# Four PSUM banks and two sets of weights for the first group's attention

**Trace summary.** The page is one execution under the profiler, slowest core; times in us unless marked ns, Lnnn a source line. Parts: engine busy times, 40 slices in busy tenths (PEclk is TensorE's granted clock), DMA queues, the critical chain, the costliest instruction groups (busy, mean ns, idle before and its releaser), DMA issues.

```text
span 781.8 us, 13022 instructions
## 1 busy us (share of the span) xinstructions
PE 674.6 (86%) x4642; PEld 464.8 (59%) x4642; DVE 572.5 (73%) x1158; ACT 397.6 (51%) x668; POOL 296.5 (38%) x388
## 2 busy tenths in 40 slices
PE   5777599879789999799599997898799989859984
PEld 3566468768446774478265775586358647725542
DVE  3676776763577869975798759976763897479994
ACT  2485385254576443536865523655862352475521
POOL 4133113120055684542345945522414341234432
PEclk9967689879799999999899989999999999989996
DMA  6152302000000000000000000000000000000000
GB/s 212 41 200 96 123 26 82 15 14 2 1 13 3 13 15 1 0 15 2 21 15 15 0 1 1 2 2 2 21 1 1 1 1 1 1 21 0 1 1 20
DMA packets 8943, 19.60 MB, mean 25 GB/s; under 512 B 2057, under 2 KB 4777, under 8 KB 8113
## 3 DMA queue, kind: packets, MB, share of 16 engines
q1 hardware_dynamic: 7152, 15.63, 5.7%
q10 hardware_dynamic: 1728, 3.15, 1.4%
HBM read 17.20 MB, written 1.57 MB: 24 GB/s over the span
## 4 chain that ended last, share of the span: by engine, by line
PE 59%; DVE 22%; issue 10%; ACT 5%; POOL 3%; DMA 1%; DVEq 0%; SPq 0%; POOLq 0%
PE ps L856 6%; PE ps L860 5%; PE ps L859 5%; PE ps L857 5%; PE ps L858 5%; DVE scan_arena L1642 5%; PE ps L1165 4%; DVE ps L1632 3%; PE ps L1117 3%; PE ps L1092 3%; PE ps L1079 3%; PE ps L1108 3%; PE ps L950 2%; PE ps L937 2%; PE ps L962 2%
## 5 line engine op out<-in xcount | busy, mean ns | idle before, releaser
L562 POOL TENSOR_TENSOR scan_arena<-scan_arena,s_x 128x512 f32<-128x512 f32 x96 | 121.8, 1269 | 122.3 <-ACT scan_arena L779 122.2
L1642 DVE TENSOR_TENSOR_SCAN scan_arena<-scan_arena,ps 128x512 f32<-128x512 f32 x96 | 116.9, 1218 | 2.7
L769 ACT ACTIVATE scan_arena<-s_dt,a_all 128x512 f32<-128x512 f32 x96 | 68.6, 718 | 91.2 <-DVE scan_arena L1642 90.8
L1632 DVE SCALAR_TENSOR_TENSOR ps<-ps,ra_all,scan_arena 128x512 f32<-128x512 f32 x96 | 72.3, 753 | 29.2 <-PE ps L860 17.5
L856 PE MATMUL ps<-x_h,sw_h 128*128 128x512 f16 x192 | 76.4, 398 | 19.0 <-DVE scan_arena L1642 11.3
L857 PE MATMUL ps<-x_l,sw_h 128*128 128x512 f16 x192 | 76.0, 396 | 0.0
L858 PE MATMUL ps<-x_h,sw_l 128*128 128x512 f16 x192 | 75.4, 393 | 0.0
L859 PE MATMUL ps<-x_d,sw_d 128*128 128x512 f16 x192 | 74.8, 390 | 0.0
L860 PE MATMUL ps<-x_e,sw_d 128*128 128x512 f16 x192 | 74.8, 390 | 0.0
L554 POOL TENSOR_TENSOR scan_arena<-scan_arena 128x512 f32<-128x512 f32 x44 | 55.9, 1270 | 49.6 <-DVE scan_arena L1650 49.5
L1650 DVE SCALAR_TENSOR_TENSOR scan_arena<-ps,scan_arena 128x512 f32<-128x512 f32 x96 | 65.9, 687 | 8.7 <-PE ps L860 6.9
(11 more groups left out here) (297 smaller groups left out, 1793.1 us busy)
## 6 DMA issues: line engine op xcount, KB each, us to landing
scan_arena<-in_w_scan_dram SPq DMA_DIRECT2D x5, 1280.0 KB
x_raw<-in_x_t_dram ACTq DMA_DIRECT2D x12, 256.0 KB, 2.7
scan_arena<-in_w_exp_dram SPq DMA_DIRECT2D x3, 768.0 KB
w<-in_w_dram SPq DMA_DIRECT2D x1, 1728.0 KB
out_dram<-scan_arena SPq DMA_DIRECT2D x8, 192.0 KB, 1.9
scan_arena<-in_w_att_dram SPq DMA_DIRECT2D x1, 1152.0 KB
scan_arena<-in_w_att_dram SPq DMA_DIRECT2D x1, 576.0 KB
s_dt<-in_x_t_dram SPq DMA_DIRECT2D x2, 256.0 KB, 5.9
```

Of the source, the lines that this page charges most:

```text
L562: tt(s_w[:, i % NW, :], s_w[:, i % NW, :], s_x[:, i // N1, :], ALU.mult).then_inc(s_wxs.sem, 1)
L769: act(s_a[:, i % NA_, :], s_dt[:, i // N1, :], ACT.Exp, scale=a_all[:, i:i + 1]).then_inc(s_as.sem, 1)
L1632: stt(out=scan_in(g, i), in0=o, scalar=ra_all[:, i:i + 1], in1=w, op0=ALU.mult, op1=ALU.mult).then_inc(s_bx.sem, 1)
L1642: e.tensor_tensor_scan(s_h[:, i % NH, :], s_a[:, i % NA_, :], scan_in(g, i), 0.0, ALU.mult, ALU.add).then_inc(s_hs.sem, 1)
```

**Timings so far.**

| what | value |
|---|---|
| time, median of 3 runs (lowest, highest) | 783.69 us (780.88, 784.09) |
| the profiled execution's own time | 783.59 us |
| its span in the trace | 781.8 us |
| PE (TensorE matmul) busy | 674.6 us, 86% |
| DVE (VectorE) busy | 572.5 us, 73% |
| ACT (ScalarE) busy | 397.6 us, 51% |
| POOL (GpSimd) busy | 296.5 us, 38% |
| mean granted TensorE clock | 0.921 |

**Reference program.**

```python
h = _L0_tok_ref(x, ...)                      # windowed attention, queries max-pooled: 256 -> 128 tokens
h = h + _L0_attn_ref(_layernorm(h), ...)     # attention by random features
h = h + _L0_ffn_ref(_layernorm(h), ...)      # three experts, one chosen for each sequence
h = h + _L1_attn_ref(_layernorm(h), ...)     # selective scan, 16 states a channel
h = h + _L1_ffn_ref(_layernorm(h), ...)      # 192 -> 128 -> 192 -> 192, then a layer norm

# _L0_tok_ref, the part that the change touches (12 heads of 16, two windows)
qkv = (x @ Wqkv + bqkv).reshape(b, n1, nw, 3, HEADS, HEAD_DIM).transpose(3, 0, 4, 2, 1, 5)
q, k, v = (qkv[0], qkv[1], qkv[2])
q = jnp.max(q.reshape(b, HEADS, nw, Q_STRIDE, n1 // Q_STRIDE, HEAD_DIM), axis=3)
attn = jax.nn.softmax(jnp.einsum('bhwqd,bhwkd->bhwqk', q * scale, k), axis=-1)
o = jnp.einsum('bhwqk,bhwkd->bhwqd', attn, v)
return o.transpose(0, 2, 3, 1, 4).reshape(b, nw * nq, DIM_OUT) @ Wproj + bproj
```

**Change tried.** The first group (`g == 0`) from its second sequence on (`b > 0`) takes banks 1, 2, 6 and 7 in turn, and every odd sequence puts its weights in a second place, `t_p2`, in an area of `arena` that the attention did not use. TensorE issues the next sequence's scores of chunks 0 and 1 ahead of this sequence's weighted values, and those of chunk 2 right behind them; VectorE takes maximum and subtraction of chunks 0 and 1 ahead of this sequence's reciprocal. The waits for the split expert weights go from the start of `middle` to the first expert product, the place where the experts' biases land goes from `arena` to the part of `h` of groups 2 and 3, and `ORDER` is another on all four engines, for the whole kernel.

```diff
+        def four_banks(g, b):
+            return g == 0 and b > 0
+        t_p2 = arena[:, (4 + HP) * GT:(4 + HP) * GT + W * HP * P].rearrange("p (n q) -> p n q", q=P)
+        def weights_of(g, b, c):
+            t = t_p2 if four_banks(g, b) and b % 2 else t_p
+            return t[:, 4 * c:4 * c + 4, :]
...
-        S_BANK = (1, 2, 1)
-        T_BANK = (2, 1, 2)
+        S_BANK, S_ODD, S_EVEN = (1, 2, 1), (6, 7, 1), (1, 2, 6)
+        T_BANK, T_ODD, T_EVEN = (2, 1, 2), (2, 6, 7), (7, 1, 2)
...
# scores_in_halves (TensorE)
-                if b:
+                if four_banks(g, b):
+                    if b == 1:
+                        e.wait_ge(c_bcs, 3)
+                    else:
+                        wait(e, t_sub, g, 3 * b)
+                        wait(e, t_ptl, g, 3 * b - 2)
+                elif b:
                     wait(e, t_ptl, g, 3 * b)
...
# scores_of_rest (TensorE)
-                wait(e, t_sub, g, 3 * b + 1)
+                if four_banks(g, b):
+                    wait(e, t_ptl, g, 3 * b - 1)
+                else:
+                    wait(e, t_sub, g, 3 * b + 1)
...
# weights_transposed (TensorE)
                 wait(e, t_exp, g, 3 * b + c + 1)
-                if c < 2:
+                if four_banks(g, b):
+                    if c:
+                        wait(e, t_sub, g, 3 * b + c)
+                    else:
+                        wait(e, t_ptl, g, 3 * b)
+                elif c < 2:
                     wait(e, t_sub, g, 3 * b + c + 2)
...
# attention (TensorE)
                 for b in range(GB):
-                    yield from scores_in_halves(g, b)
+                    if not four_banks(g, b):
+                        yield from scores_in_halves(g, b)
                     if b:
                         yield from out_transposed(g, b - 1)
-                    yield from scores_of_rest(g, b)
+                    if not four_banks(g, b):
+                        yield from scores_of_rest(g, b)
...
                     if b + 1 < GB:
                         yield from values(g, b + 1)
+                    if b + 1 < GB and four_banks(g, b + 1):
+                        yield from scores_in_halves(g, b + 1)
                     yield from weighted_values(g, b)
+                    if b + 1 < GB and four_banks(g, b + 1):
+                        yield from scores_of_rest(g, b + 1)
...
# middle (TensorE)
                 if g == 0:
-                    for c in range(1, 2 + E):
-                        e.wait_ge(c_lo[c], 3 if c > 1 else 2)
-                        e.wait_ge(c_hi[c], 5 if c > 1 else 2)
+                    e.wait_ge(c_lo[1], 2)
+                    e.wait_ge(c_hi[1], 2)
...
+                yield
+                if g == 0:
+                    for c in range(2, 2 + E):
+                        e.wait_ge(c_lo[c], 3)
+                        e.wait_ge(c_hi[c], 5)
                 yield from up(0)
...
# less_max (VectorE)
-                    if b:
+                    if four_banks(g, b):
+                        if b > 1:
+                            wait(e, t_ops, g, b - 1)
+                    elif b:
                         wait(e, t_ops, g, b)
...
# attention (VectorE)
                         yield from values_lo(g, b + 1)
+                    if b + 1 < GB and four_banks(g, b + 1):
+                        yield from less_max(b + 1, 0)
+                        yield from less_max(b + 1, 1)
                     yield
                     wait(e, t_ops, g, b + 1)
```

More of the change, by code:

```diff
@@ L167, in tower @@
         t_p = sb("t_p", [P, W * HP, P])
-        t_pt = [t_p[:, 4 * c:4 * c + 4, :].rearrange("p a b -> p (a b)").bitcast(fp16) for c in range(3)]
         t_o, t_ot = sb("t_o", [P, W * HP, D]), sb("t_ot", [HP * D, 2, W, NQ])
@@ L173, in tower, with weights_hl @@
         arena = sb("arena", [P, (6 + HP) * GT + 2 * H * M + KV + 2 * GB * H])
+        def four_banks(g, b):
[4 more added lines that the diff above has]
+            return t[:, 4 * c:4 * c + 4, :]
+        def weights_hl(g, b, c):
+            return weights_of(g, b, c).rearrange("p a b -> p (a b)").bitcast(fp16)
         p_f, p_qp, p_kp, p_kv3, p_n, p_r = carve(arena, [
@@ L190, in tower @@
         stage, = carve(scan_arena, [(P, 2, 2, STG)])
-        rows, fwoT_a, fwoT_r, fw2_a, fw2_r, tbv_b, fb2_a, fb2_r, fb2_ab, fb2_rb, b_stage, featrow = carve(arena, [
-            (1, ROWS, C), (P, C), (CR, C), (P, I), (CR, I), (HP * D, 2, P), (P, 1), (CR, 1), (P, P), (CR, P), (P, 2, F), (P, M)])
+        rows, fwoT_a, fwoT_r, fw2_a, fw2_r, tbv_b, fb2_a, fb2_r, fb2_ab, fb2_rb, featrow = carve(arena, [
+            (1, ROWS, C), (P, C), (CR, C), (P, I), (CR, I), (HP * D, 2, P), (P, 1), (CR, 1), (P, P), (CR, P), (P, M)])
+        b_stage = [h[:, n, :, :].rearrange("p a b -> p (a b)") for n in (2, 3)]
         k_xa, k_xr, f_h, k_xn = carve(scan_arena, [(P, GT), (CR, GT), (I, GT), (P, GB, C)])
@@ L255, in tower, with s_bank, t_bank @@
         CHUNKS = [[(w, 2 * c + j) for w in range(W) for j in range(2)] for c in range(3)]
-        S_BANK = (1, 2, 1)
-        T_BANK = (2, 1, 2)
+        S_BANK, S_ODD, S_EVEN = (1, 2, 1), (6, 7, 1), (1, 2, 6)
+        T_BANK, T_ODD, T_EVEN = (2, 1, 2), (2, 6, 7), (7, 1, 2)
+        def s_bank(g, b, c):
+            return ((S_ODD if b % 2 else S_EVEN) if four_banks(g, b) else S_BANK)[c]
+        def t_bank(g, b, c):
+            return ((T_ODD if b % 2 else T_EVEN) if four_banks(g, b) else T_BANK)[c]
         ROT = (5, 3, 4)
@@ L287, in tower @@
             'POOL': (
-                'A21 M3 A7 M A2 M A2 M3 A6 M4 S2 M A2 S5 A3 S4 A S5 A M A S3 M A2 S8 A S3 A2 S10 M3 S8 A3 S A S2 M2 S3 M3 '
-                'S2 A3 S4 A4 S10 A M A S5 M S13 A S A M2 S M S8 A2 S5 M2 S3 M3 S6 M S2 M S5 M S3 M2 S9 M2 S29'
+                'A21 M3 A7 M2 A4 M3 A6 M4 S2 A2 M S2 A S3 A S2 A4 S A S3 M2 S9 A S4 A S2 A S2 A S9 M3 S6 A2 S3 A S3 A M2 S3 '
+                'M3 S2 A5 S8 A2 S A2 S15 M2 S2 A S7 A M S M2 S8 A2 S5 M2 S3 M2 S M S8 M2 S4 M S4 M2 S7 M2 S30'
             ),
             'ACT': (
[6 rows of a table removed]
[6 rows of a table added]
             ),
             'PE': (
[8 rows of a table removed]
[8 rows of a table added]
             ),
             'DVE': (
[10 rows of a table removed]
[10 rows of a table added]
             ),
@@ L385, in load_chunk @@
                     for r in (64, 96):
-                        e.dma_start(b_stage[r:r + 1, c % 2, :], b_exp[c - 2:c - 1, :]).then_inc(d_stage[c % 2], 16)
+                        e.dma_start(b_stage[c % 2][r:r + 1, :], b_exp[c - 2:c - 1, :]).then_inc(d_stage[c % 2], 16)
             def load_x(b):
@@ L613, in split_chunk @@
                     for p in (64, 96):
-                        act(w1_e[p:p + 1, r], b_stage[p:p + 1, c % 2, :], ACT.Copy, scale=scale).then_inc(c_hi[c], 1)
+                        act(w1_e[p:p + 1, r], b_stage[c % 2][p:p + 1, :], ACT.Copy, scale=scale).then_inc(c_hi[c], 1)
             def evac_qk(g, b, rest):
@@ L654, in exp_chunk @@
                     wait(e, t_sub, g, 3 * b + c + 1)
-                    act(t_p[:, 4 * c:4 * c + 4, :], t_p[:, 4 * c:4 * c + 4, :], ACT.Exp, scale=D ** -0.5).then_inc(t_exp.sem, 1)
+                    act(weights_of(g, b, c), weights_of(g, b, c), ACT.Exp, scale=D ** -0.5).then_inc(t_exp.sem, 1)
                 def load_x(n):
@@ L666, in keep_transposed @@
                     wait(e, t_pT, g, 3 * b + c + 1)
-                    act(t_pt[c][:, 0:GT], bank(T_BANK[c]), ACT.Copy).then_inc(t_pth.sem, 1)
+                    act(weights_hl(g, b, c)[:, 0:GT], bank(t_bank(g, b, c)), ACT.Copy).then_inc(t_pth.sem, 1)
                 yield
@@ L936, in scores_in_halves @@
                         r = slice(64 * c, 64 * c + 64)
-                        last = mm(bank(S_BANK[c], P, P * k, P * k + P), t_qm[r, w, 2 * (j % 2):2 * (j % 2) + 2, :], t_ka[r, w, :],
+                        last = mm(bank(s_bank(g, b, c), P, P * k, P * k + P), t_qm[r, w, 2 * (j % 2):2 * (j % 2) + 2, :], t_ka[r, w, :],
                                   start=True, stop=True)
@@ L947, in scores_of_rest @@
                     e.wait_ge(c_pad, 3)
-                wait(e, t_sub, g, 3 * b + 1)
+                if four_banks(g, b):
+                    wait(e, t_ptl, g, 3 * b - 1)
+                else:
+                    wait(e, t_sub, g, 3 * b + 1)
                 for k, (w, j) in enumerate(CHUNKS[2]):
-                    last = mm(bank(S_BANK[2], P, P * k, P * k + P), t_qmr[:, w, 2 * j - 8:2 * j - 6, :], t_kr[:, w, :], start=True,
+                    last = mm(bank(s_bank(g, b, 2), P, P * k, P * k + P), t_qmr[:, w, 2 * j - 8:2 * j - 6, :], t_kr[:, w, :], start=True,
                               stop=True)
@@ L961, in weights_transposed @@
                 for k in range(4):
-                    last = tr(bank(T_BANK[c], P, P * k, P * k + P), t_p[:, 4 * c + k, :], ident[:, :])
+                    last = tr(bank(t_bank(g, b, c), P, P * k, P * k + P), weights_of(g, b, c)[:, k, :], ident[:, :])
                 last.then_inc(t_pT.sem, 1)
```

(21 more changed lines are left out.)

**Outcome.** Slower: a run takes 1.3% more time than it did.

| | before | after |
|---|---|---|
| time, median of 4 runs (lowest to highest) | 782.29 us (777.54 to 784.09) | 792.65 us (787.80 to 794.78) |
| ratio, 95% interval | | 1.0134 [1.0099, 1.0168] |
| span of the profiled execution | 781.8 us | 792.2 us |
| PE busy, DVE busy | 674.6, 572.5 us | 683.1, 571.7 us |
| mean granted TensorE clock | 0.921 | 0.921 |

The account below looks back on a forecast made before the run. It took the engine-to-engine chain through one sequence as the bound from some 25 to 92 us; 10.4 - 4.2 + 3 + 1.5 = 10.7 us saved, less 2 us, gave 8.7 us and 775 us, between 768 and 783.

Parts of the forecast that it names:

- waits from engine to engine, not a full engine, bound the first group's attention: From some 25 to 92 us nothing is full; the chain from engine to engine through one sequence bounds it.
- such a gain moves later work forward: TensorE is full from 100 us on, so time saved ahead of that is worth itself at the end.
- the three passages between sequences: First group's attention: scores of chunks 0 and 1, maximum and subtraction run beside values and weighted values, saving 10.4 us.
- 4.2 come back: VectorE's two maxima and two subtractions ahead of the reciprocal, 2.8 us, half hidden, return 4.2 us over three passages.
- 3 us more for the scores of chunk 2: Chunk-2 scores beside reciprocal and normalisation hide about 1 us of each 2.05, 3 us more saved.
- The half that I had let the weighted values hide: Ahead of the reciprocal, weighted values hide about half of VectorE's 2.8 us of maxima and subtractions.
- the splits of loaded weights would move behind the attention: Scan-weight splits of 1.40 and 1.49 us leave the attention's chain for later VectorE room; half counted, 1.5 us saved.
- a reserve of 2 us: Taken off the saving because the whole kernel's new order may lose or win a few us anywhere.
- The case named for slower: Splits pushed into the first group's middle, where TensorE is full, and worse mixing of later groups: 789 us; slower 0.10.
- The moved waits for expert weights: Later waits for expert weights gain nothing by themselves; they only allow the later splits.

**Why the prediction was wrong.**

The prediction was 775 us, 768 to 783, faster. The kernel took 792.65 us against 782.29, slower by 1.3% [1.0%, 1.7%]. The main cause is the new order of the engines' work, which the diff replaces for the whole kernel beside the banks. With the old order put back and the rest of the change kept the kernel took 781.48 us, 0.12% less than before (interval -0.27% to +0.03%); with the new order and the banks turned off it took 796.18 us, 1.6% more.

**That waits from engine to engine, not a full engine, bound the first group's attention: right.** VectorE is busy 7.09 and TensorE 7.14 of 10 us at 50 to 60 us after, and under the new order the first group's stretch from its first output `h` to its last fell from 41.1 us without banks to 36.4 us with them. That such a gain moves later work forward held up to the last handover: with banks, the first group's last `h` came 5.0 us earlier and the last group's 5.5, but the first product with `pairmask` behind it 3.9. TensorE was not full from 100 us on, as I had read off one stretch of 10 us: before the change it was busy 12.39 of 20 us at 150 to 170 us.

**That the three passages between sequences would give 10.4 us, of which 4.2 come back, and 3 us more for the scores of chunk 2, 9.2 us net: oversized.** The first group's last `h` came 5.0 us earlier by the banks under the new order, and under the old one 0.8 us (91.3 against 92.1). I had misread the chain: I counted the scores of chunks 0 and 1 (2.06 us) in every passage, but before they stand in it once, at 75.60 us, and those of chunk 2 twice, at 48.31 and 64.15. And what comes back was too small: with banks and the old order the time from reciprocal to `h` fell by 8.3 us over three sequences, but the maxima and subtractions that VectorE now takes first cost 7.4 us ahead of the reciprocals, not 4.2. The half that I had let the weighted values hide was right for the third passage of the changed kernel: of the 2.65 us from the first maximum to the reciprocal, the last 1.4 lie behind the last product of the weighted values:

```profile
78.43 0.18 PE L1012 MATMUL ps<-t_vh,t_p 128*128 128x33 f16 x1
```

Under the old order splits had already filled that time in the first two passages (in the first, 1.44 and 0.96 us), so there the maxima and subtractions came on top whole. A third and fourth bank help an operation to start early only if its engine can take it early for nothing.

**That the splits of loaded weights would move behind the attention, "where VectorE has room", and give 1.5 us: the step that failed.** I took it from a busy share, 6.84 of 10 us, and did not follow the splits to their new places. The two scan splits that stood in the chain at 82.34 and 84.97 us did leave it, but forward, to 69.60 and 71.71. Others moved as well, and these cost. The splits of the attention weights stood at 18.48 and 19.80 us, in time that VectorE had free; now they stand in the chain of the first sequence, between a maximum and its subtraction. On ScalarE a pair that ran at 105.48 us outside the chain now stands in it, between two squares of the middle (L726). The chain after:

```profile
31.89 0.04 DVE t_mx L1499
...
32.50 1.35 DVE aw_l L1400
33.88 1.36 DVE aw_d L1403
35.27 0.04 DVE t_p L1507
...
109.36 0.59 ACT arena L726
109.98 1.27 ACT sw_h L623
111.25 1.16 ACT sw_d L624
112.43 0.60 ACT arena L726
```

With nothing but the splits moved to their new places, in the old mixing of all other work and with the banks, the kernel took 790.16 us instead of 781.48; its first sequence ended 2.9 us later and its first middle took 3.7 us longer. In the changed kernel the first sequence is 2.7 us later than before, and its first middle takes 110.9 us instead of 104.0, of which the splits are one part and the mixing another.

The Trainium skill says in "PSUM — Partial Sum Buffer", section "Engine vs sequencer instructions", that the queues of ScalarE, VectorE and GpSimd are strictly first in, first out. The traces agree: with the new order from the last handover on, the 0.16 us operation `ln_ve` of VectorE, ready at 551.6 us, started at 554.40 behind one that waited.

Putting the splits back within the new order did not help: 799.18 us; four of them, 6.0 us, then stood in the chain in front of work of group 1. So what the places of the splits cost can't be parted cleanly from the mixing of attention and middle around them. Both together, the order up to the end of the first group's middle, cost 6.1 us (787.62 against 781.48).

**That the rest of the new order could be left at a reserve of 2 us: the second miss.** From the handover to the last group on, the new order alone cost 4.6 us (786.10 against 781.48 us), all of it before 597 us: from the last attention's output to the first product with `pairmask` (the end of the handover) it took 46.2 us instead of 40.9. Scan products of group 2 went ahead of the last group's middle. They got 10 us ahead by tile 7 of 24, and then tile 11 was 3.4 us behind: it came behind that middle, and no other group was left to fill in. Whether the late layer norm or the early scan products cost more was not tested.

**The case named for slower came in part**, for 789 us: splits in the first group's middle and a worse mixing of the later groups. The splits also cost in the first sequence, ahead of the middle, and of the later groups only the last handover cost anything. It was given one chance in ten. The diff replaced every turn of four engines, and that deserved more than a reserve. The moved waits for expert weights were not tested by themselves; the kernel with the old order kept them and lost nothing.

The parts add up: 6.1 us in the front and 3.9 to 4.6 us in the handover make 10.0 to 10.7 of the 11.2 us between the two kernels with banks, old order and new. These are differences of medians, each known to within 1 to 3 us by its interval; with the handover alone put back in the changed kernel the time fell by 3.3 us, and the two intervals overlap. Not settled is which of the many moved turns of the front costs what.

**What to carry to other kernels.**

A busy share below 100% is no place to put work: read what stands behind the new place on the same engine, and whether another engine waits for it. Where a diff changes a mechanism and the order of all engines at once, price the order from the points where one stage hands over to the next; the cheap test is to put the old order under the new mechanism. Near the end of the pipeline the last group's path goes first: here, work of an earlier group that ran ahead of it bought nothing.

**What the runs showed of the hardware.**

At the last handover of the changed kernel TensorE stands still for 4 us, waiting for the last write of `h`, and its granted clock then lies at 0.50 (of the two levels, the one of 1.2 GHz) until about 568 us; it is busy for 9.99 of the 12 us from 556 on. The rows (from:to and length in us, busy us of TensorE, its weight loads, VectorE, ScalarE and GpSimd, then granted clock, DMA share and GB/s):

```profile
552.00:556.00 4.00, 0.00 (x0) 0.00 (x0) 1.92 (x6) 3.92 (x7) 0.00 (x0) 0.85 0.29 98
556.00:562.00 6.00, 4.45 (x10) 1.34 (x10) 3.88 (x15) 4.68 (x7) 2.02 (x3) 0.50 0.02 4
562.00:568.00 6.00, 5.54 (x17) 2.83 (x18) 5.35 (x7) 4.35 (x8) 4.77 (x9) 0.50 0.00 0
568.00:580.00 12.00, 12.00 (x65) 6.66 (x64) 11.17 (x16) 6.27 (x10) 5.03 (x9) 0.98 0.00 0
```

A scan product of five matmuls takes 5 x 0.43 us there instead of 5 x 0.22. It is not the main cost of the handover: with the new order there alone TensorE waited 2.52 us, the granted clock was 0.53 from 557 to 560 us and 0.86 in the 2 us behind, and the handover still took 46.2 us, against 48.1 in the changed kernel and 40.9 before.

The Trainium skill, "Perfetto Trace Analysis", section "Matmul Optimizations", advises to use all eight PSUM banks. Here two more banks in the attention were worth 0.12% with the old order, which the interval does not tell from nothing.
